# Reciprocals, the last affine and the last additions from GpSimd to VectorE, and ScalarE's table loaded at the start

### What is the reference?

```python
def _layer_norm(x, g, b):
    mean = jnp.mean(x, axis=-1, keepdims=True)
    std = jnp.std(x, axis=-1, keepdims=True, ddof=1)
    return g * (x - mean) / (std + EPS) + b       # EPS = 1e-08

for i in range(L):                                # L = 3
    enc = _mha_layer(q, k, v, Wq[i], bq[i], Wk[i], bk[i], Wv[i], bv[i], gamma[i], beta[i])
    enc = jax.nn.leaky_relu(enc @ Wff[i] + bff[i], negative_slope=0.2) + enc
    q, k, v = (enc, enc, enc)
```

### What was edited?

For layers 6 to 8 POOL stops after the deviation; DVE adds 1e-8 and takes the reciprocal with its own instruction, after `(x - mean) * gamma`. For layer 8 of the second group DVE also multiplies by the reciprocal and adds beta, in four operations of 128 columns, and makes the last addition `x + leaky`; PE and the store wait for DVE there instead of POOL. ACT makes one activation (a Copy of one column) before anything else, on memory that POOL sets at the start. The order of DVE's list is unchanged.

```diff
@@ -306,8 +306,8 @@
         addff; 1.3.1 down; 1.3.3 wo; 1.3.1 addff; 1.3.2 down addff; 1.3.3 down addff; 1.4.1 addwo; 1.4.0 addwo; 1.4.2
         addwo; 1.4.3 addwo; 1.5.0 addwo down; 1.5.1 addwo down; 1.5.2 addwo down; 1.5.3 addwo down; 1.6.0 sum n1;
         1.6.1 sum n1; 1.6.0 leaky; 1.6.1 leaky; 1.6.2 sum n1; 1.6.3 sum; 1.6.2 leaky; 1.6.3 n1; 1.7.0 sum n1; 1.6.3
-        leaky; 1.7.1 sum n1; 1.7.0 leaky; 1.7.1 leaky; 1.7.2 sum n1; 1.7.3 sum n1; 1.7.2 leaky; 1.7.3 leaky; 1.8.0 sum
-        n1; 1.8.1 sum n1; 1.8.2 sum n1; 1.8.3 sum n1; 1.8.1 leaky; 1.8.0 leaky; 1.8.2 leaky; 1.8.3 leaky
+        leaky; 1.7.1 sum n1; 1.7.0 leaky; 1.7.1 leaky; 1.7.2 sum n1; 1.7.3 sum n1; 1.7.2 leaky; 1.7.3 leaky; 1.8.0
+        sum; 1.8.1 sum; 1.8.2 sum; 1.8.3 sum
     """,
 }
 
@@ -552,6 +552,7 @@
         PT = sb("PT", [P, NPT, 1024])
         expo = sb("expo", [P, 3, NT])
         warm = sb("warm", [P, 128], BF16)
+        spare = sb("spare", [P, 1])
 
         section = Section(known)
         banks = Banks(ctx, nc, section)
@@ -644,7 +645,7 @@
                         sp.dma_start(C[s][:], c_g[section.group, s]).then_inc(*c_in[s].mark(by=16))
                 for section.group in range(GROUPS):
                     for s in range(STREAMS):
-                        sp.wait_ge(*pool.at("enc", 8, s))
+                        sp.wait_ge(*(vec if section.group == GROUPS - 1 else pool).at("enc", 8, s))
                         sp.dma_start(o_g[section.group, s], X[s][:]).then_inc(*x_out[s].mark(by=16))
                 for s in range(STREAMS):
                     sp.wait_ge(*x_out[s].at())
@@ -725,7 +726,7 @@
                             pe.wait_ge(*pool.at("enc", a, s))
                         turn(X[s] if a else Xin[s], use)
                     elif name == "x1":
-                        pe.wait_ge(*pool.at("x1", a, s))
+                        pe.wait_ge(*(vec if a == 8 and section.group == GROUPS - 1 else pool).at("x1", a, s))
                         turn(X[s], use)
                     elif name == "q":
                         pe.wait_ge(*vec.at("q", a, s))
@@ -1020,6 +1021,9 @@
                         return spent.at(a, s, v, ago=ago)
                     return banks.ready("O", a, s, v // 2 if PAIRS[a] == 8 else 1, ago=ago)
 
+                section.group = 0
+                act.wait_ge(*pool.at("warm"))
+                act.activation(spare[:], warm[:, 0:1], ACT.Copy)
                 walk("ACT", step)
 
             @block.vector
@@ -1040,14 +1044,30 @@
                         dve.tensor_scalar(dst[:, j, :], src[:, j, :], mv[lane(tag)][:, j, 0:1], rstd[lane(tag)][:, j:j + 1],
                                           ALU.subtract, ALU.mult).then_inc(*vec.mark(*tag))
 
+                def final(a):
+
+                    return a == 8 and section.group == GROUPS - 1
+
                 def norm_affine(name, *tag):
 
-                    s = tag[-1]
+                    a, s = tag[1:]
+                    i = lane(tag)
                     dve.wait_ge(*vec.at("mv", *tag))
                     for j in range(NT):
-                        dve.scalar_tensor_tensor(out=Y[s][:, j, :], in0=X[s][:, j, :], scalar=mv[lane(tag)][:, j, 0:1],
+                        dve.scalar_tensor_tensor(out=Y[s][:, j, :], in0=X[s][:, j, :], scalar=mv[i][:, j, 0:1],
                                                  in1=rowb(name + "_g"), op0=ALU.subtract, op1=ALU.mult
                                                  ).then_inc(*vec.mark("scaled", *tag))
+                    if a >= 6:
+                        dve.wait_ge(*pool.at("dev", *tag))
+                        dve.tensor_scalar(dev[s][:], dev[s][:], 1e-8, None, ALU.add).then_inc(*vec.mark("dev", *tag))
+                        dve.wait_ge(*vec.at("dev", *tag))
+                        dve.reciprocal(rstd[i][:], dev[s][:]).then_inc(*vec.mark("rstd", *tag))
+                    if final(a):
+                        dve.wait_ge(*vec.at("rstd", *tag))
+                        for j in range(NT):
+                            dve.scalar_tensor_tensor(out=X[s][:, j, :], in0=Y[s][:, j, :], scalar=rstd[i][:, j:j + 1],
+                                                     in1=rowb(name + "_b"), op0=ALU.mult, op1=ALU.add
+                                                     ).then_inc(*vec.mark(*tag))
 
                 def absent(sums, a, s):
 
@@ -1221,6 +1241,9 @@
                         y = Y[s].rearrange("p j c -> p (j c)")
                         dve.scalar_tensor_tensor(out=y, in0=banks.of(*use)[:, 0:TOK], scalar=1.0, in1=y, op0=ALU.mult,
                                                  op1=ALU.max).then_inc(*banks.drain(use, vec, "leaky", a, s))
+                        if final(a):
+                            dve.wait_ge(*vec.at("leaky", a, s))
+                            dve.tensor_tensor(X[s][:], X[s][:], Y[s][:], ALU.add).then_inc(*vec.mark("enc", a, s))
                     elif name[:4] == "silu":
 
                         c = int(name[4])
@@ -1316,16 +1339,15 @@
                                      ).then_inc(*pool.mark("ve", *tag))
                     g_.wait_ge(*pool.at("ve", *tag))
                     g_.tensor_tensor(dev[s][:], ve[i][:], expo[:, 1, :], ALU.pow).then_inc(*pool.mark("dev", *tag))
-                    g_.wait_ge(*pool.at("dev", *tag))
-                    g_.tensor_scalar(ve[i][:], dev[s][:], 1e-8, None, ALU.add).then_inc(*pool.mark("deve", *tag))
-                    g_.wait_ge(*pool.at("deve", *tag))
-                    g_.tensor_tensor(rstd[i][:], ve[i][:], expo[:, 2, :], ALU.pow).then_inc(*pool.mark("rstd", *tag))
 
                 def affine(name, *tag):
 
                     s = tag[-1]
-                    g_.wait_ge(*vec.at("scaled", *tag))
-                    g_.wait_ge(*pool.at("rstd", *tag))
+                    if tag[1] >= 6:
+                        g_.wait_ge(*vec.at("rstd", *tag))
+                    else:
+                        g_.wait_ge(*vec.at("scaled", *tag))
+                        g_.wait_ge(*pool.at("rstd", *tag))
                     if section.group == 0:
                         g_.wait_ge(*row_in.at())
                     g_.tensor_tensor(X[s][:], Y[s][:], rstd[lane(tag)][:].unsqueeze(2).broadcast_to((P, NT, 128)),
@@ -1347,7 +1369,8 @@
                     elif name == "kvstats":
                         deviation(False, "kv", a, s)
                     elif name == "n1":
-                        affine(f"n{a}" if a < 3 else f"e{a}", "x1", a, s)
+                        if not (a == 8 and section.group == GROUPS - 1):
+                            affine(f"n{a}" if a < 3 else f"e{a}", "x1", a, s)
                     elif name == "n3":
                         affine("n3", "n3", a, s)
                     elif name == "n3q" or (name == "addwo" and a > 3) or (name == "addff" and a == 3):
@@ -1360,8 +1383,9 @@
                         g_.wait_ge(*(banks.ready("x", 3, s) if a == 3 else vec.at("q", a, s)))
                         add_bias(name, a, s)
                     elif name == "leaky":
-                        g_.wait_ge(*vec.at("leaky", a, s))
-                        g_.tensor_tensor(X[s][:], X[s][:], Y[s][:], ALU.add).then_inc(*pool.mark("enc", a, s))
+                        if not (a == 8 and section.group == GROUPS - 1):
+                            g_.wait_ge(*vec.at("leaky", a, s))
+                            g_.tensor_tensor(X[s][:], X[s][:], Y[s][:], ALU.add).then_inc(*pool.mark("enc", a, s))
 
                 walk("POOL", step)
 

```

### What does the profiler show before the change?

How to read it: one execution, slowest core, us unless ns; L and a number is a source line. 1 busy time by engine, 2 the same in 40 slices (tenths; PEclk the granted TensorE clock), 3 DMA queues, 4 the chain that set the end, 5 groups by cost and what they waited for, 6 DMA issues and landing times. The chain is left out here.

```text
span 1126.8 us, 37457 instructions
## 1 busy us (share of the span) xinstructions
PE 1048.8 (93%) x16315; PEld 752.2 (67%) x16350; DVE 829.3 (74%) x2316; ACT 596.4 (53%) x857; POOL 333.6 (30%) x417
## 2 busy tenths in 40 slices
PE   7979989989999999999999999989999999999986
PEld 4647666657667776666676776656767777766664
DVE  5787888876476645788787879999576674669885
ACT  4424445555666455544555445536676565474552
POOL 4021245510110203254450322454110110235546
PEclk9989899999999999999999999999999999999998
DMA  7000000000000000000000000000000000000001
GB/s 247 3 20 17 7 3 3 2 1 3 2 3 2 2 12 10 20 2 2 1 20 3 22 3 3 2 2 2 2 2 3 3 2 3 1 1 2 1 1 38
DMA packets 13715, 13.52 MB, mean 12 GB/s; under 512 B 617, under 2 KB 13170, under 8 KB 13298
## 3 DMA queue, kind: packets, MB, share of 16 engines
q1 hardware_dynamic: 13554, 11.14, 3.1%
HBM read 9.04 MB, written 2.10 MB: 10 GB/s over the span
## 5 line engine op out<-in xcount | busy, mean ns | idle before, releaser
L963 ACT ACTIVATE PT<-pair 128x1024 f32<-128x1024 f32 x184 | 183.6, 1026 | 155.6 <-PE pair L887 136.3
L1283 DVE TENSOR_REDUCE mx<-pair 128x16 f32<-128x1024 f32 x184 | 219.1, 1216 | 40.7 <-PE pair L887 31.5
L913 PEld LDWEIGHTS pair<-V,PT 128*64 128x64 f32 x5888 | 182.6, 138 | 42.2 <-issue 30.7
L881 PEld LDWEIGHTS pair<-KQ 32*128 32x128 f32 (+3 forms) x4416 | 159.3, 159 | 75.7 <-issue 17.0
L881 PE MATMUL pair<-KQ 32*128 32x128 f32 (+3 forms) x4416 | 192.1, 264 | 16.1 <-ACT PT L963 4.0
L913 PE MATMUL pair<-V,PT 128*64 128x32 f32 (+2 forms) x5888 | 196.7, 223 | 4.5 <-DVE Y L1086 1.5
L687 PE MATMUL pair<-xf,W_all 128*128 128x512 f32 x336 | 175.8, 620 | 2.7 <-ACT xf L929 1.5
L1310 POOL TENSOR_SCALAR ve<-mv 128x4 f32<-128x4 f32 x64 | 16.4, 256 | 540.6 <-DVE mv L1033 509.5
L929 ACT ACTIVATE KQ<-pair,c 128x512 f32<-128x512 f32 x160 | 100.2, 690 | 65.4 <-PE pair L687 65.2
L663 PE MATMUL pair<-warm 128*128 128x512 bf16 x294 | 105.8, 394 | 9.6 <-ACT xf L929 1.6
L929 ACT ACTIVATE xf<-pair 128x512 f32<-128x512 f32 x80 | 47.6, 597 | 87.3 <-PE pair L674 87.0
(11 more groups left out here) (114 smaller groups left out, 1639.1 us busy)
## 6 DMA issues: line engine op xcount, KB each, us to landing
W_all<-weights SPq DMA_DIRECT2D x1, 2880.0 KB, 13.4
Xin<-x SPq DMA_DIRECT2D x8, 256.0 KB, 3.2
C<-ctx SPq DMA_DIRECT2D x8, 256.0 KB, 4.0
out<-X SPq DMA_DIRECT2D x8, 256.0 KB, 2.8
row<-rows SPq DMA_DIRECT2D x1, 1024.0 KB, 6.2
c<-const SPq DMA_DIRECT2D x1, 536.0 KB, 5.4
W_all<-weights SPq DMA_DIRECT2D x1, 192.0 KB, 3.2
c<-const SPq DMA_DIRECT2D x1, 80.5 KB, 2.0
```

Source lines behind the costliest of these rows:

```text
L881: last[u] = pe.matmul(banked[u // 2][:, at:at + 2 * S], stationary[rows_, seq].rearrange("p r t -> p (r t)"), moving[rows_, seq].rearrange ...
L913: mm = pe.matmul(outputs[s][r, at:at + n], p[:, u, b, side, :], V[:, first:first + n], start=True, stop=True)
L963: act.activation(PT[:, place, :], banks.of("B", a, s, v)[:], ACT.Exp, scale=float((D // (2 * PAIRS[a])) ** -0.5)).then_inc(*banks.drain((" ...
L1283: dve.tensor_reduce(dst, banks.of("A", a, s, v)[:].rearrange("p (u m t) -> p u m t", u=2, t=S), AX.X, ALU.max).then_inc(*banks.drain(("A", ...
```

### What were the times without the change?

| what | value |
|---|---|
| time, median of 3 runs | 1126.12 us (1125.83 to 1130.57) |
| the profiled execution's own time | 1129.36 us |
| its span in the trace | 1126.8 us |
| PE busy | 1048.8 us (93%) |
| DVE busy | 829.3 us (74%) |
| ACT busy | 596.4 us (53%) |
| POOL busy | 333.6 us (30%) |
| chain that ended last, by engine | PE 25%, DVE 19%, POOL 3%, ACT 1% |
| POOL `rstd<-ve,expo` 128x4 (`pow`) | x64, 67.3 us, 1051 ns each |
| POOL `X<-X,row` 128x512 | x48, 61.9 us, 1289 ns each |

### What was predicted before the run?

TensorE was busy 93%, but in the second group's last layers the chain of waits ran mostly through DVE, partly POOL. Minus 1.2, plus 1 and plus 0.5 summed to about plus 0.3 us, thus no change: 1126.0 us, range 1121.0 to 1131.0.

### What happened to the run time?

New time over old: 1.013, so slower.

The changed kernel took 1142.75 us (median of 4 runs, 1141.35 to 1145.29), the kernel before beside it 1127.13 us (4 runs, 1125.83 to 1130.57). The ratio is 1.013, with a 95% interval of 1.0105 to 1.0154: about 15 us lost. The forecast was 1126 us, in a range of 1121 to 1131 us.

What follows compares the result with a forecast made beforehand.

Steps and rivals of the forecast that it cites:

- the stage of layers 6 and 7: Layers 6 and 7, second group: crossings gain about 1 us each, DVE's added work counts 3 or 4; net plus 1 us.
- The start: First evacuation: the 1.28 us table load, made in advance, leaves the path; minus 1.2 us if nothing else arrives late.
- The last layer: Second group's layer 8: DVE's added scaling and bias against a faster last stream and last addition; net plus 0.5 us.
- the last stream's normalization: Last layer, moments to POOL's last bias addition: 6.5 us before, about 3.5 us on DVE, a gain of 3.
- the other streams' insertions: Last layer: streams 0 to 2 delay the last attention nearly 6 us in all; DVE regains about 2 us lost beside POOL.
- The last addition: End of the last layer: the last of four additions, 4.93 us together, gets 0.5 us shorter.
- The rival named in the prediction: DVE, in order, stands at each reciprocal behind POOL's queue: 8 us more, 1134 us; slower by over 0.5% had chance 0.19.

### Why was the prediction wrong?

**Main cause.** The kernel got slower because of the 24 additions and reciprocals, each behind a wait for GpSimd's deviation, that were put into VectorE's in-order list in layers 6 to 8. With them alone the kernel took 1137.4 us against 1128.2 us (ratio 1.0075, 1.0041 to 1.0109), 8.5 us by the ratio, of the 14.7 us that the whole change cost. What stands in the list is the reason, and no relief of GpSimd is needed for it: two operations more on VectorE whose result nobody reads cost 7.5 us, a bare wait for GpSimd's deviation 7.1 us, both together 13.1 us.

**The step that failed: the stage of layers 6 and 7, forecast at plus 1 us.** It counted eight normalizations, those of the second group, and left out the first group's twelve in layers 6 to 8. For the eight the trace gives what was forecast: it falls back by 1.0 us there, and by 2.5 us in the kernel with the same wait and as much work added while GpSimd kept its chain. The first group's twelve were never weighed, and there and just behind them the trace falls back by 9.9 us. The look was at the end of the span alone, and the busy shares (TensorE 93%, VectorE 74%) do not show such a place. In that stretch TensorE waits again and again for small VectorE operations (the masks' rows, the negated maxima), and whatever stands ahead of them in the list delays it. In one place it stood still for 1.73 us where it had gone straight on before. There about 0.5 us came from the two inserted operations and 1.2 us from two small VectorE operations that now ran beside GpSimd's wide ones, released earlier by the change; with the wait and the work added and GpSimd not relieved, TensorE stood for 0.53 us there.

**What was not foreseen: the granted clock.** TensorE's clock was at its full 2.4 GHz throughout this stretch before; in the changed trace it fell to 0.5 of that five times for 3.4 us. The first fall came after TensorE had been busy 1.82 of 3.80 us. One fall costs about 1.5 us, as a kernel with two of them in unchanged code shows, so five are about 7.5 of the 9.9 us. Over all runs the mean clock says the same: 0.979 in each of the changed kernel's runs but one (0.980), 0.988 in 28 runs of the kernel before, which is worth at most 9.7 of the 14.7 us. What brings the falls on stays open. No trace with VectorE's list unchanged in that stretch had more than two, and those with the reciprocals moved had five, at nearly the same products. But one with the two operations added had two and one with the bare wait four, and in the runs with added work, added waits or both the mean clock is lower by no more than 1.5 to 2.1 us of TensorE's time, uncertain by up to 3 us, against losses of 7.1 to 13.1 us. So those kernels most likely lose mainly by the delays themselves.

**The start, forecast at minus 1.2 us.** The load left the path of the first evacuation, 1.3 us earlier, and that was all: the product that reads it stands in TensorE's list behind the second stream's transpose, which waits for its input. The next evacuation came 0.15 us earlier. With the early load alone the kernel took 1128.15 against 1128.17 us, with an interval of minus 2.8 to plus 1.5 us. The forecast's own condition, "if nothing else there arrives late", was the one that failed. The changed kernel's trace is even 4.0 us behind by 37 us, mostly by a lower clock of TensorE there. Two other kernels, without the early load, were 3.4 us behind at the same place and three with the same code for the start 0.8 to 1.2 us, so no edit is shown to cause it.

**The last layer, forecast at plus 0.5 us.** It cost more, and the agreement of the two traces is in part luck: from the first stream's moments to the end of the last addition it is 35.5 us against 35.0 us, but before the clock had fallen in this layer for 3.4 us. In a trace where unchanged code kept the full clock there, it took 34.0 us. So the layer costs 1.5 us. Two terms came as forecast: the last stream's normalization gained 2.6 us (forecast 3), and the other streams' insertions cost 3.6 us (forecast about 4 after what contention gives back). The last addition became about 0.5 us shorter (forecast 0.5), but began 1.1 us later after the last normalization, since the other streams' additions now stand in the same list; that was left out. Timed alone, the last layer's part cost 3.6 us (ratio 1.0032, 1.0012 to 1.0051). Its mean clock was also lower, 0.985 over ten runs, worth at most 2.8 us; in its trace two falls lie in code that it does not change. Why they came there is not known.

**The rival named in the prediction** (VectorE in order stands at each reciprocal behind GpSimd, every delay reaches the chain: 8 us) was the right one in kind, and its 8 us is near what the reciprocals alone cost. It was held for unlikely, and its price left out both the first group and the clock. The nearness is thus luck in part. The three parts timed alone, about 0, 8.5 and 3.6 us, make 12.1 of 14.7 us; the intervals are wide enough for the rest, and no run shows where it lies.

### What carries over to other kernels?

On an engine that works through a fixed list, a small operation costs what waits behind it, not its share of the engine: ask of each insertion which operation of another engine is next in line after it, and ask it in every stretch where the edited helper is called, not only at the end of the span. A wait put into such a list is an insertion too, however short it looks in the table of waits. Where TensorE is close to the limit, look whether the granted clock falls in the new trace and not in the old: such a fall cost 1.5 us here. Compare the same products and the clock of several executions before a difference of a few microseconds is given to an edit; the trace of the kernel before had a fall of its own in the last layer, and it hid 1 us.

### What did the runs show of the hardware?

- The falls of the granted clock to 0.5 between 455 and 717 us all took 3.4 us, and in the changed kernel and the one with the reciprocals alone they came at nearly the same products of TensorE. Two falls came where TensorE had been busy 8.63 of 9.20 us (last layer alone) and 8.74 of 9.10 us (changed kernel).
- The first 37 us of these traces end up to 4.1 us later than in the kernel before, and by 0.8 to 3.4 us where the code for the start is the same. In the changed kernel TensorE's 128x512 product still took 0.63 us at 13.9 us, before 0.38 us from 10.7 us on.
- VectorE's product of two 128x8 tiles took 1.00 us instead of 0.17 while GpSimd's 128x512 addition ran, and ended with it. Its operation on one 128x4 tile took 0.54 instead of 0.17 us beside GpSimd's 128x512 multiplication. Beside GpSimd's power of a 128x4 tile (494.17 to 495.21 us before) the product of 128x8 kept its 0.17 us.
- VectorE's addition and reciprocal of 128x4 took 0.17 and 0.18 us; GpSimd's power for the same reciprocal had taken 1.05 us.
